# Turning the attention-side x tiles on VectorE by way of DRAM instead of on TensorE, and moving one TensorE wait

## The chip, the core and the metric

The kernel runs on one core of one Trainium2 chip. The metric is the device time of one execution in microseconds (us); smaller is better. The engines of a core work side by side, each through its own list of instructions in order: TensorE (PE in the profile, PEld for its weight loads), VectorE (DVE), ScalarE (ACT), GpSimd (POOL) and SyncE (SP, which here only issues DMAs). They wait for each other on semaphores. Matrix products land in PSUM; everything else lies in SBUF or in DRAM.

## What is computed

The input q has 8 x 512 = 4096 rows (tokens) of 256 numbers. Each row is normalised, and the result is the sum of the row, an attention over 1024 fixed keys, a shared feed-forward block, and two of eight expert blocks chosen per row.

```python
x = L0_attn_q
xn = _layernorm(x, axis=-1)
# attention: 1024 keys, a scale per batch taken from four rows of the batch
scale = q[:, ::step].reshape(b, -1)
qk = jnp.einsum('bsd,btd->bst', q, k)
softmax_qk = jax.nn.softmax(qk * scale[:, None, :], axis=-1)
attn = jnp.einsum('bst,btv->bsv', softmax_qk, v)
# feed-forward: shared block plus the two best of eight experts, hidden size 1024
shared = new_gelu(xf @ Wfc_s + bfc_s) @ Wproj_s + bproj_s
topk_p, topk_i = jax.lax.top_k(jax.nn.softmax(xf @ Wr, axis=-1), 2)
for e in range(8):
    h = new_gelu(xf @ Wfc[e] + bfc[e]) @ Wproj[e] + bproj[e]
    routed = routed + h * gate[:, e:e + 1]
return x + attn + shared + routed
```

## The kernel before

The tokens are worked on in 16 tiles of 256 rows. Every number is kept as a high and a low half-precision part, and each product is three matrix products. A tile that TensorE is to multiply must stand turned, features on the partitions: that is `x_t`, 128 x 1024 for a tile.

The program has four stages, each a fixed order written out by hand for every engine.

1. **Shared block, tiles 0 to 7** (about 7 to 108 us). For tile i TensorE runs `up_shared(i)` (48 products into `ps_h`), the two halves of `down(i - 1)` (24 products each into `ps_v`), and between them the ranking matmuls of tile i, `tr1(i + 1)` (eight transposes of the next tile into `ps_t`) and `router(i + 1)`. ScalarE applies the gelu and makes the high parts; VectorE makes the low parts (`h_split`), normalises the next tile (`xn`), splits it (`x_split`), copies the transposes to `x_t` (`copy_xt`), and does the routing arithmetic (`front_a`, `front_b`). The weights of this stage are split at the start; the low part of the down weights is made by VectorE in two pieces, counted by the semaphore `s_wlo`, and TensorE waits for both ahead of the loop over the tiles, so ahead of `up_shared(1)`.
2. **Attention, 32 steps** (about 118 to 305 us). In step u TensorE transposes the probabilities of query block u, computes the scores of block u + 2, does side work, and multiplies the probabilities of block u - 1 with the values. The side work prepares tiles 8 to 15 for the experts, one tile in three steps, in a PSUM bank borrowed from the values (`side[u % 2]`): in phase 0 the router of tile i - 1, in phase 1 its ranking, in phase 2 the eight transposes of tile i (`tr1_side`). VectorE's step is: finish the block before last, split the probabilities, scale the scores of block u + 2, and then the side work of the phase (0: `xn` of tile i and the routing of tile i - 1; 1: `x_split` of tile i and the ranking of tile i - 1; 2: `copy_xt` of tile i and the statistics of tile i + 1). GpSimd writes the rows of a routed tile to the experts' slots in DRAM (`scatter`, four indirect DMAs) and makes the low parts of the expert weights, which ScalarE scales and SyncE stores and loads 1 MB at a time (`store_job`, `load_job`).
3. **Experts, 40 blocks.** SyncE and ScalarE load a block's rows from the slots as four quarter rows of 128 half-precision numbers (`load_slots`), and VectorE turns them with one 32 x 32 block transpose (`turn_slots`, line 1187).
4. **Shared block, tiles 8 to 15**, with the sums of the routed rows and the stores of the output.

The wait that is moved stands ahead of the loop at the end of the start-up:

```python
            router(1)
            pe.wait_ge(s_wlo, 2)
            for i in range(1, NA):
                up_shared(i, i)
```

## Time and profile before

| | us |
|---|---|
| median of three runs | 775.47 (775.29 to 775.96) |
| profiled execution, its own time | 777.09 |
| its span, first to last instruction | 775.3 |
| TensorE busy | 755.6 (97%) |
| VectorE busy | 467.4 (60%) |
| ScalarE busy | 447.7 (58%) |
| GpSimd busy | 229.7 (30%) |

The profile is of one execution. Its busy shares are means over stages with different limits, so the views used below are those of single stretches: the timeline of an engine (start, length, instruction, how many were merged, and in brackets the idle time before it and what ended it), the list of who waited for whom, and the busy time and granted TensorE clock of stretches.

### The profile page before, as it was taken

What the parts mean: (1) busy time and instruction counts of PE and PEld (TensorE: products, weight loads), DVE (VectorE), ACT (ScalarE), POOL (GpSimd) and SP (SyncE); (2) the same over time, 40 slices, a digit from 0 to 9 for tenths busy, and PEclk for the clock granted to TensorE, in tenths of its full rate; (3) what the DMA queues carried; (4) which work ended last, traced back from release to release, by engine and by line L of the source; (5) the groups of instructions that cost most, each with busy time, mean ns of one, the idle gap of its engine ahead of it and who ended that gap; (6) DMA issues with size and microseconds to landing.
All of it is one profiled execution on the core that took longest, in us unless ns stands there. A gap on an engine that the chain in (4) does not pass through costs nothing.

```text
span 775.3 us, 21328 instructions
## 1 busy us (share of the span) xinstructions
PE 755.6 (97%) x6938; PEld 643.3 (83%) x6938; DVE 467.4 (60%) x1162; ACT 447.7 (58%) x862; POOL 229.7 (30%) x272
## 2 busy tenths in 40 slices
PE   4899999999999999999999999999999999999998
PEld 3688877777777777999899988888888888888887
DVE  5778758878887688445454544444444444436776
ACT  5466447666667784465655655555444555444552
POOL 2254424656566763022122211221221221220000
PEclk9899999999999999999999999999999999999999
DMA  9632321565656867765522567647465647304564
GB/s 307 202 124 98 106 87 56 183 230 214 225 185 232 301 228 251 221 173 128 167 67 68 132 178 213 180 125 216 127 176 159 172 133 216 96 28 143 164 204 151
DMA packets 104669, 129.19 MB, mean 167 GB/s; under 512 B 60240, under 2 KB 86192, under 8 KB 98208
## 3 DMA queue, kind: packets, MB, share of 16 engines
q1 hardware_dynamic: 79504, 106.20, 44.3%
q0 software_dynamic: 6480, 17.77, 6.2%
q10 hardware_dynamic: 18624, 4.46, 2.9%
q8 instruction: 32, 0.52, 0.3%
q14 instruction: 29, 0.24, 0.1%
HBM read 88.27 MB, written 40.13 MB: 166 GB/s over the span
## 4 chain that ended last, share of the span: by engine, by line
PE 89%; DVE 4%; issue 2%; ACT 2%; DMA 1%; SPq 0%; another core or an unknown queue 0%; ACTq 0%; POOL 0%; DVEq 0%; POOLq 0%
PE ps_v L1389 33%; PE ps_h L1369 32%; PE ps_v L1525 10%; PE ps_h L1461 10%; PE ps_t L1475 3%; ACT h L782 1%; DVE h_split L986 1%; DMA x_split<-slots_x 1%; PE ps_t L1318 1%; PE ps_v L1318 0%; DVE xn L948 0%; ACT h_split L788 0%; DMA acc<-in_L_attn_q_dram 0%; DVE v_split L1047 0%
## 5 line engine op out<-in xcount | busy, mean ns | idle before, releaser
L986 DVE TENSOR_TENSOR h_split<-h,h_split 128x512 f16<-128x512 f32 (+1 forms) x224 | 142.7, 642 | 162.4 <-ACT h_split L788 139.0
L782 ACT ACTIVATE h<-ps_h,b_fc 128x256 f32<-128x256 f32 (+1 forms) x320 | 125.7, 443 | 156.5 <-PE ps_h L1369 156.5
L1369 PE MATMUL ps_h<-x_t,w_split 128*128 128x256 f16 (+1 forms) x1920 | 193.3, 261 | 0.4 <-DVE x_t L1187 0.3
L1389 PE MATMUL ps_v<-w_stage,h_split 128*128 128x256 f16 x1704 | 192.6, 273 | 0.3 <-DVE h_split L986 0.3
L1369 PEld LDWEIGHTS ps_h<-x_t,w_split 128*128 128x128 f16 x1920 | 170.3, 98 | 17.9 <-DVE x_t L1187 0.5
L1389 PEld LDWEIGHTS ps_v<-w_stage,h_split 128*128 128x128 f16 x1704 | 166.3, 98 | 19.5 <-issue 0.5
L726 POOL DMA_INDIRECT tokens_y<-prob,to_i x71 | 73.5, 1036 | 326.0 <-DMA tokens_y<-prob,to_i 183.9
L788 ACT CAST h_split<-h 128x512 f16<-128x512 f32 (+1 forms) x224 | 130.7, 584 | 10.1
L782 ACT ACTIVATE h<-ps_h,b_t 128x256 f32<-128x256 f32 x128 | 53.4, 467 | 70.1 <-PE ps_h L1369 66.9
L1369 PE MATMUL ps_h<-x_t,w_shared 128*128 128x256 f16 x756 | 87.4, 276 | 4.0 <-DVE w_shared L1013 4.0
L1525 PE MATMUL ps_v<-v_split,p_t 128*128 128x256 f16 x768 | 88.9, 272 | 0.0
L1461 PE MATMUL ps_h<-k_t,x_t 128*128 128x512 f16 x384 | 88.1, 379 | 0.0
L1389 PE MATMUL ps_v<-w_shared,h_split 128*128 128x256 f16 x768 | 87.6, 273 | 0.0
L1369 PEld LDWEIGHTS ps_h<-x_t,w_shared 128*128 128x128 f16 x756 | 74.5, 99 | 13.6 <-DVE w_shared L1013 4.1
L1389 PEld LDWEIGHTS ps_v<-w_shared,h_split 128*128 128x128 f16 x768 | 74.7, 98 | 8.9
L1525 PEld LDWEIGHTS ps_v<-v_split,p_t 128*128 128x128 f16 x768 | 73.6, 98 | 9.7
L690 POOL DMA_INDIRECT slots_x<-x_split,pos_i x64 | 63.1, 986 | 27.5 <-issue 14.3
L827 ACT ACTIVATE prob<-prob,neg_max 128x1024 f32<-128x1024 f32 x32 | 36.8, 1150 | 58.0 <-DVE neg_max L1085 58.0
L1461 PEld LDWEIGHTS ps_h<-k_t,x_t 128*128 128x128 f16 x384 | 37.6, 98 | 38.1
L1224 DVE SCALAR_TENSOR_TENSOR prob<-ps_v,b_pj 128x256 f32<-128x256 f32 x71 | 29.8, 419 | 54.7 <-PE ps_v L1389 54.4
L1081 DVE CUSTOM_DVE_ANT_0 prob<-ps_h,scale_b 128x1024 f32<-128x1024 f32 x32 | 39.0, 1220 | 20.9 <-PE ps_h L1461 20.9
L1187 DVE STREAM_TRANSPOSE x_t<-x_split 128x1024 f16<-128x1024 f16 (+1 forms) x40 | 44.8, 1119 | 0.9 <-DMA x_split<-slots_x 0.9
(157 smaller groups left out, 591.6 us busy)
## 6 DMA issues: line engine op xcount, KB each, us to landing
w_split<-wpack SPq DMA_DIRECT2D x17, 1024.0 KB, 5.5
w_stage<-wpack SPq DMA_DIRECT2D x17, 1024.0 KB, 5.4
wpack<-w_split SPq DMA_DIRECT2D x8, 1024.0 KB
wpack<-h_split SPq DMA_DIRECT2D x8, 1024.0 KB, 5.0
y_rows<-tokens_y SPq DMA_DIRECT2D x32, 256.0 KB, 3.3
b_pj<-bias_e SPq DMA_DIRECT2D x40, 128.5 KB
w_stage<-in_L_ffn_Wfc_dram SPq DMA_DIRECT2D x4, 1024.0 KB
scale_b<-key_scale SPq DMA_DIRECT2D x8, 512.0 KB, 6.1
```

What stands on the lines that cost most here:

```text
L690: g.indirect_dma_start(slots_x, bass.IndirectOffsetOnAxis(ap=pos_i[par][:, c:c + 1], axis=0), x_split[i % 3][:, a, :], None).then_inc(s_sc ...
L726: g.indirect_dma_start(tokens_y, bass.IndirectOffsetOnAxis(ap=to_i[par][:, a:a + 1], axis=0), y_sb[par][:, a, :], None).then_inc(s_y_out, 16)
L782: ins = nc.scalar.activation(h32[:, hc, 0:n], ps_h[:, hc * TILE:hc * TILE + n], ACT.Gelu_apprx_tanh, bias=bias[:, hc:hc + 1], scale=1.0 / WS)
L788: nc.scalar.copy(h_split[par][:, 0, 2 * b:2 * b + 2, 0:n], h32[:, 2 * b:2 * b + 2, 0:n]).then_inc(s_hhi, 1)
L827: nc.scalar.activation(prob[par][:, :], prob[par][:, :], ACT.Exp, bias=neg_max[par][:, 0:1], accum_out=row_sum[par][:, 0:1]).then_inc(s_ex ...
L986: ve.tensor_tensor(h_split[par][:, 1, 2 * b:2 * b + 2, 0:n], h32[:, 2 * b:2 * b + 2, 0:n], h_split[par][:, 0, 2 * b:2 * b + 2, 0:n], ALU.s ...
L1081: ve.tensor_tensor_reduce(out=prob[par][:, :], in0=ps_h[:, par * KEYS:(par + 1) * KEYS], in1=scale_b[b % 2][:, :], scale=1.0, scalar=-3.0e ...
L1187: ve.transpose(x_t[:, par, :, 0:n].rearrange("p c (b t) -> p b c t", t=32), x_quad[par][:, 0:n // 32, :].rearrange("p b (r c) -> p b c r", ...
L1369: ins = mm(ps_h[:, hc * TILE:hc * TILE + cols], wv[:, wl, c, hc * P:(hc + 1) * P], x[:, xl * DC + c, 0:cols], start=n == 0, stop=n == 3 * ...
L1389: ins = mm(ps_y[a][:, :], h_split[par][:, xl, c, a * P:(a + 1) * P], wv[:, wl, c, :], start=n == 0, stop=n == 3 * HC - 1)
L1461: ins = mm(ps_h[:, lo:lo + 512], x_t[:, i, ql * DC + c, par * P:(par + 1) * P], k_t[:, kl * DC + c, half * 512:(half + 1) * 512], start=n ...
L1525: ins = mm(ps_y[par][:, :], p_t[par][:, pl, c, :], v_split[:, vl, c, :], start=n == 0, stop=n == 3 * KC - 1)
```

## The change

Three things are changed.

- **The turning of tiles 9 to 15.** The eight transposes on TensorE (`tr1_side`) and VectorE's copy of them are gone. SyncE stores the split tile, 256 KB, to a DRAM buffer `x_pass` (phase 1), loads it back in phase 2 as four quarter rows of 64 KB into the buffer of `xn`, and in phase 0 of the next tile VectorE turns it with one block transpose into `x_t` (`turn_pass`).
- **The routing a step later.** Router in phase 1 (was 0), ranking in phase 2 (was 1), the indirect writes of GpSimd at the start of the following phase 0, ahead of the weight work of that step (was behind it in phase 2). The count over all tiles and the first table work move from step 23 to 24, the next table work from 24 to 25.
- **The wait for the low part of the shared down weights** moves from ahead of `up_shared(1)` to ahead of `down(0)`.

```diff
+            def store_pass(i):
+                par = i % 2
+                if passed(i) > 1:
+                    wait_ge(sp, s_pass_in[par], 16 * QUADS * (passed(i) - 1))
+                wait_ge(sp, s_hl, 2 * i)
+                sp.dma_start(rows(x_pass, par * TILE, TILE), x_split[i % 3][:, :, 0:ROW]).then_inc(s_pass_out[par], 16)
+
+            def load_pass(i):
+                par = i % 2
+                wait_ge(sp, s_row_out[par], 16 * (i // 2 + 1))
+                wait_ge(sp, s_pass_out[par], 16 * passed(i))
+                for qd in range(QUADS):
+                    src = x_pass[par * TILE:(par + 1) * TILE, qd * QW:(qd + 1) * QW].rearrange("(b t) f -> t b f", t=32)
+                    sp.dma_start(xn_quad[par][qd * 32:(qd + 1) * 32, :, :], src).then_inc(s_pass_in[par], 16)
...
                 if phase == 1 and i < SHARED:
                     store_row(i)
+                    store_pass(i)
+                if phase == 2 and i < SHARED:
+                    load_pass(i)
...
-                if u == 0:
-                    scatter(NA - 1)
+                if phase == 0 and i - 2 < SHARED:
+                    scatter(i - 2)
...
-                if phase == 2 and i - 1 < SHARED:
-                    scatter(i - 1)
...
             def tables(u):
-                if u == 23:
+                if u == 24:
...
-                if u == 24:
+                if u == 25:
...
+            def turn_pass(i):
+                par = i % 2
+                dve.wait_ge(s_pass_in[par], 16 * QUADS * passed(i))
+                ve.transpose(x_t[:, i, :, :].rearrange("p c (b t) -> p b c t", t=32),
+                             xn_quad[par].rearrange("p b (r c) -> p b c r", r=32)).then_inc(s_xt, 1)
...
-                if phase == 0 and i - 1 < SHARED:
+                if phase == 0 and k and i - 1 < SHARED:
+                    turn_pass(i - 1)
+                if phase == 1 and i - 1 < SHARED:
                     front_a(route=i - 1, bank=side[u % 2])
-                if phase == 1 and i - 1 < SHARED:
+                if phase == 2 and i - 1 < SHARED:
                     front_b(route=i - 1, bank=side[u % 2])
-                if phase == 2 and i < SHARED:
-                    copy_xt(i, bank=side16[u % 2])
...
-            pe.wait_ge(s_wlo, 2)
...
+                if i == 1:
+                    pe.wait_ge(s_wlo, 2)
                 down(i - 1, 1 - i % 2, w_shared[1], (0,))
...
-                if phase == 0 and i - 1 < SHARED:
+                if phase == 1 and i - 1 < SHARED:
                     router(i - 1, bank)
-                if phase == 1 and i - 1 < SHARED:
+                if phase == 2 and i - 1 < SHARED:
                     rank(i - 1, bank)
-                if phase == 2 and i < SHARED:
-                    tr1_side(i, u)
```

TensorE at the end of the start-up, before: the last ranking matmul of tile 0, the router of tile 1 (`ps_t<-wr_s`), the first and second bank of `up_shared(1)` (`ps_h`), each with the semaphores it waits for.

```order
L1355 MATMUL ps_t<-mask_sum,ones_h 128x8
L1341 MATMUL ps_t<-wr_s,x_t 128x16 [waits s_rb,s_xt]
L1341 MATMUL ps_t<-wr_s,x_t 128x16 x7
L1369 MATMUL ps_h<-x_t,w_shared 128x256 [waits s_gelu,s_xt,s_wlo]
L1369 MATMUL ps_h<-x_t,w_shared 128x256 x11
```

The same place in the change, as far as the first half of `down(0)` (`ps_v`).

```order
L1367 MATMUL ps_t<-wr_s,x_t 128x16 [waits s_rb,s_xt]
L1367 MATMUL ps_t<-wr_s,x_t 128x16 x7
L1395 MATMUL ps_h<-x_t,w_shared 128x256 [waits s_gelu,s_xt]
L1395 MATMUL ps_h<-x_t,w_shared 128x256 x11
...
L1415 MATMUL ps_v<-w_shared,h_split 128x256 [waits s_hlo,s_wlo]
L1415 MATMUL ps_v<-w_shared,h_split 128x256 x23
```

The wait for `s_wlo` has moved over 48 products, to an instruction that waits for `s_hlo` in any case.

TensorE in the attention, before, from the scores of a phase 2 to the router of the next phase 0 (`ps_h<-k_t`: scores, `ps_v<-ident_h`: side transposes, `ps_v<-v_split`: values, `ps_t<-ident_f`: probabilities, `ps_v<-wr_s`: router).

```order
L1461 MATMUL ps_h<-k_t,x_t 128x512 x12
L1318 MATMUL ps_v<-ident_h,x_split 128x128 x8
L1525 MATMUL ps_v<-v_split,p_t 128x256 x24
L1475 MATMUL ps_t<-ident_f,prob 128x128 x8
L1461 MATMUL ps_h<-k_t,x_t 128x512 x12
L1341 MATMUL ps_v<-wr_s,x_t 128x16 x8
```

The same place in the change (`ps_v<-mask` and `ps_v<-mask_sum`: ranking).

```order
L1488 MATMUL ps_h<-k_t,x_t 128x512 x12
L1378 MATMUL ps_v<-mask,before 128x8
L1381 MATMUL ps_v<-mask_sum,ones_h 128x8
L1378 MATMUL ps_v<-mask,before 128x8
L1380 MATMUL ps_v<-mask,ones_h 128x8
L1381 MATMUL ps_v<-mask_sum,ones_h 128x8
L1548 MATMUL ps_v<-v_split,p_t 128x256 x24
L1502 MATMUL ps_t<-ident_f,prob 128x128 x8
L1488 MATMUL ps_h<-k_t,x_t 128x512 x12
L1548 MATMUL ps_v<-v_split,p_t 128x256 x24
```

The eight transposes have left TensorE's row, the ranking has moved into phase 2, and phase 0 has no side work.

SyncE in steps 4 to 6, before, with the buffers' numbers (`key_scale<-xn`: one row of a tile; `wpack`: a finished job; `w_stage`: the next job).

```order
L421 DMA key_scale<-xn0 1x512
L416 DMA wpack<-w_split0 128x4096
L407 DMA w_stage0<-in_L0_ffn_Wfc_dram 128x2x1024
L416 DMA wpack<-w_split1 128x4096
L407 DMA w_stage1<-in_L0_ffn_Wfc_dram 128x2x1024
```

The same steps in the change, for tile 10.

```order
L428 DMA key_scale<-xn0 1x512
L436 DMA x_pass<-x_split1 128x2x512
L423 DMA wpack<-w_split0 128x4096
L414 DMA w_stage0<-in_L0_ffn_Wfc_dram 128x2x1024
L444 DMA xn0<-x_pass 32x8x128 x4
L423 DMA wpack<-w_split1 128x4096
```

The store of the tile now stands ahead of the 2 MB of a job, and the four quarter loads behind them.

## Rows read from the trace of the kernel before

**Rows 1.** The page's chain of work that ended last, by engine
```profile
PE 89%; DVE 4%; issue 2%; ACT 2%; DMA 1%; SPq 0%; another core or an unknown queue 0%; ACTq 0%; POOL 0%; DVEq 0%; POOLq 0%
```
**Rows 2.** TensorE's waits: engine, line, releaser, us in total, times, longest
```profile
PE ps_h L1369 <- DVE w_shared L1013: 4.0, 1, 4.0
```
**Rows 3.** TensorE's timeline, 17 to 37 us: start, length, instructions [idle before]
```profile
18.71 0.34 PE L1341 MATMUL ps_t<-wr_s,x_t 128*128 128x16 f16 x8 [0.92 <-DVE slot_of L968]
23.02 7.14 PE L1369 MATMUL ps_h<-x_t,w_shared 128*128 128x256 f16 x48 [3.96 <-DVE w_shared L1013]
30.00 2.78 PE L1389 MATMUL ps_v<-w_shared,h_split 128*128 128x256 f16 x24
...
36.02 5.40 PE L1369 MATMUL ps_h<-x_t,w_shared 128*128 128x256 f16 x48
```
**Rows 4.** Stretches: busy us of PE, PEld, DVE, ACT, POOL; granted clock; DMA, GB/s
```profile
20.00:24.00 4.00, 0.98 (x5) 0.74 (x6) 4.00 (x6) 0.73 (x2) 0.00 (x0) 0.50 0.57 182
```
**Rows 5.** VectorE's timeline, 22 to 36 us
```profile
22.88 1.28 DVE L986 TENSOR_TENSOR h_split<-h,h_split 128x512 f16<-128x512 f32 x2
...
27.32 0.69 DVE L986 TENSOR_TENSOR h_split<-h,h_split 128x512 f16<-128x512 f32 x1 [0.86 <-ACT h_split L788]
27.93 0.73 DVE L948 TENSOR_SCALAR xn<-acc,mean_var,rstd 128x256 f32<-128x256 f32 x2
...
29.80 0.70 DVE L954 TENSOR_TENSOR x_split<-xn,x_split 128x512 f16<-128x512 f32 x1
...
34.08 0.42 DVE L994 SCALAR_TENSOR_TENSOR acc<-ps_v,acc 128x256 f32<-128x256 f32 x1 [0.88 <-PE ps_v L1389]
34.42 0.68 DVE L898 COPY x_t<-ps_t 128x1024 f16<-128x1024 f16 x1
...
35.09 0.17 DVE L968 TENSOR_TENSOR slot_of<-ps_t,region 128x16 f32<-128x16 f32 x1
```
**Rows 6.** ScalarE's timeline, 20 to 33 us
```profile
20.14 0.62 ACT L788 CAST h_split<-h 128x512 f16<-128x512 f32 x1
...
28.97 0.73 ACT L763 CAST x_split<-xn 128x512 f16<-128x512 f32 x1
...
31.86 0.62 ACT L788 CAST h_split<-h 128x512 f16<-128x512 f32 x1
```
**Rows 7.** TensorE's timeline in the attention, 126 to 146 us
```profile
126.20 0.17 PE L1352 MATMUL ps_v<-mask,before 128*128 128x8 f16 x1 [0.49 <-issue]
...
132.55 0.61 PE L1318 MATMUL ps_v<-ident_h,x_split 128*128 128x128 f16 x8
132.99 2.78 PE L1525 MATMUL ps_v<-v_split,p_t 128*128 128x256 f16 x24
...
145.36 0.17 PE L1352 MATMUL ps_v<-mask,before 128*128 128x8 f16 x1
```
**Rows 8.** VectorE's timeline in the attention, 132 to 306 us
```profile
132.89 1.22 DVE L1081 CUSTOM_DVE_ANT_0 prob<-ps_h,scale_b 128x1024 f32<-128x1024 f32 x1 [0.61 <-PE ps_h L1461]
...
134.22 0.68 DVE L898 COPY x_t<-ps_v 128x1024 f16<-128x1024 f16 x1
...
139.42 1.23 DVE L1081 CUSTOM_DVE_ANT_0 prob<-ps_h,scale_b 128x1024 f32<-128x1024 f32 x1 [1.26 <-PE ps_h L1461]
...
144.37 0.48 DVE L1103 SCALAR_TENSOR_TENSOR acc<-ps_v,inv_sum,acc 128x256 f32<-128x256 f32 x1
...
147.56 0.70 DVE L954 TENSOR_TENSOR x_split<-xn,x_split 128x512 f16<-128x512 f32 x1
...
160.60 0.92 DVE L948 TENSOR_SCALAR xn<-acc,mean_var,rstd 128x256 f32<-128x256 f32 x2
...
304.89 1.25 DVE L1187 STREAM_TRANSPOSE x_t<-x_split 128x1024 f16<-128x1024 f16 x1 [0.88 <-DMA x_split<-slots_x]
```
**Rows 9.** SyncE's timeline at 298 us (the first quarter loads)
```profile
298.86 5.49 SPq L526 DMA_DIRECT2D x_split<-slots_x  x8
```
**Rows 10.** Landing of a 1 MB job load (all of line 407)
```profile
DMA to landing us min/median/max: 5.7/7.6/10.6
```

More of the change, by code:

```diff
@@ L89, in moe_attention_block @@
     wpack = dram("wpack", (EXPERTS * P, 4 * 2048), f16)
+    x_pass = dram("x_pass", (2 * TILE, ROW), f16)
     bfct_d = dram("bfct_d", (P, EXPERTS * HC), f32)
@@ L198, in moe_attention_block @@
                   for t in x_split[0:2]]
+        xn_quad = [t[:, :, :].rearrange("p a d -> p (a d)").bitcast(f16).rearrange("p (t n) -> p t n", n=QW) for t in xn]
         w_fc = w_split
@@ L214, in moe_attention_block @@
         side = [ps_v[:, a * 512:(a + 1) * 512] for a in range(2)]
-        side16 = [t.bitcast(f16) for t in side]
         def lg_ps(bank):
@@ L221, in rk_ps @@
             return bank[:, 32:32 + SUB * EXPERTS]
-        cn_ps = side[1][:, 48:48 + EXPERTS]
+        cn_ps = side[0][:, 48:48 + EXPERTS]
         bt_ps = misc[:, 128:128 + EXPERTS * HC + HC]
@@ L232, in moe_attention_block @@
         s_row_out = sem2("s_row_out")
+        s_pass_out = sem2("s_pass_out")
+        s_pass_in = sem2("s_pass_in")
         s_wproj_in = sem("s_wproj_in")
@@ L369, in x_half, with passed @@
             return x_split[i % 3][:, :, 0:ROW].rearrange("p a (f h c) -> p h a f c", h=2, c=DC)[:, hl]
+        def passed(i):
+            return (i - NA - 1) // 2 + 1
         def by_chunk(t):
@@ L760, in split_x_hi @@
                     act.wait_ge(s_scat[1 - par], 64 * ((i - 3) // 2 + 1))
-                    act.wait_ge(s_tr, i - 2)
+                    if i - 3 > NA:
+                        act.wait_ge(s_pass_out[1 - par], 16 * passed(i - 3))
+                    else:
+                        act.wait_ge(s_tr, i - 2)
                 act.wait_ge(s_xn, 2 * i + 2)
@@ L1328, in tr1 @@
                 transpose_quads(x_split[i % 3]).then_inc(s_tr, 1)
-            def tr1_side(i, u):
-                pe.wait_ge(s_hl, 2 * i)
-                pe.wait_ge(s_fin, u - 1)
-                transpose_quads(x_split[i % 3], out=side16[u % 2]).then_inc(s_tr, 1)
             def router(i, bank=misc):
@@ L1481, in side_read @@
                 i = NA + 1 + k
-                if phase == 0 and i - 1 < SHARED:
+                if phase == 1 and i - 1 < SHARED:
                     pe.wait_ge(s_ra, (i - 1) * RA + 1)
-                if phase == 1 and i - 1 < SHARED:
+                if phase == 2 and i - 1 < SHARED:
                     pe.wait_ge(s_rb, (i - 1) * RB + 2)
-                if phase == 2 and i < SHARED:
-                    pe.wait_ge(s_xt, i + 1)
-                if u == 23:
+                if u == 24:
                     pe.wait_ge(s_table, 1)
@@ L1495, in side_work @@
                 bank = side[u % 2]
-                if phase < 2 and i - 1 < SHARED:
+                if phase and i - 1 < SHARED:
                     if u < 2:
@@ L1500, in side_work @@
                         pe.wait_ge(s_fin, u - 1)
-                if phase == 0 and i - 1 < SHARED:
+                if phase == 1 and i - 1 < SHARED:
                     router(i - 1, bank)
-                if phase == 1 and i - 1 < SHARED:
+                if phase == 2 and i - 1 < SHARED:
                     rank(i - 1, bank)
-                if phase == 2 and i < SHARED:
-                    tr1_side(i, u)
-                if u == 23:
+                if u == 24:
                     pe.wait_ge(s_fin, u - 1)
```

## The prediction

> **What bounds the kernel now.** I read the chain of waits first: 89% of it is TensorE's own work [rows 1], so an instruction taken from TensorE shortens the kernel if nothing else is late, and work added elsewhere is free as long as TensorE doesn't wait for it. Next, TensorE's waits: after its first operand the longest by far is one stop of 4.0 us at the start-up, for the low part of the shared down weights [rows 2]. Third, TensorE's timeline at the two places of the change [rows 3, 7]: the reader is to see in the first the 3.96 us of idle time and 48 products of 7.14 us behind it where the same 48 take 5.40 us a tile later, and in the second that one instruction follows the other without a gap. In the attention there is one gap, 0.49 us at 126.20, where the ranking of tile 8 comes before VectorE's mask. The stretch view shows the clock at the stop: 0.50, the lower level (1.2 GHz), in 20 to 24 us, in which TensorE was busy 0.98 of 4 us [rows 4]. Last, VectorE and ScalarE at the same places [rows 5, 6, 8], since they set what TensorE finds ready.
>
> **The moved wait.** The router of tile 1 ends at 18.71 + 0.34 = 19.05 [rows 3], and `up_shared(1)` can follow at once: its input and the gelus of tile 0 are done by then or before each bank needs them (ScalarE ends tile 0 at 20.76 [rows 6], the fourth bank starts some 4 us after 19.05). At either length, 5.40 or 7.14 us, it ends at 24.45 to 26.2 instead of 30.00. `down(0)` waits for the last `h_split` of tile 0, which ends at 22.88 + 1.28 = 24.16 [rows 5]; the weight wait ends before that, so at its new place it costs nothing. Its first half (2.78) is thus done at 27.2 to 29.0, 3.8 to 5.6 us earlier than now, and if nothing else were late the gain would be 3.96 + (7.14 - 5.40) = 5.7 us.
>
> What is late next is `tr1(2)`, the transposes of tile 2. VectorE's list there is not held by TensorE until 27.32 - 0.86 = 26.46 [rows 5], so it does not start earlier. From 26.46: `h_split` 0.69, `xn` 0.73, `h_split` 0.69, and the low part of `x_split` 0.70, the last behind ScalarE's high part (0.73, [rows 6]), which can begin when `xn` is there at about 27.8. That puts the end of `x_split` at 29.3, against 29.80 + 0.70 = 30.50 now. TensorE therefore stands for 0.3 to 2.1 us, turns tile 2 until about 29.9, and ends the second half of `down(0)` at 32.6. The router of tile 2 needs `x_t` and `slot_of`: ScalarE runs its list about 1.1 us earlier than now, so its last high part ends near 31.4 (now 31.86 + 0.62 = 32.48), and behind it VectorE has `h_split` 0.69, the eviction 0.42, the copy 0.68 and `slot_of` with its neighbour 0.2 [rows 5]: 33.3. With 0.2 us of router, `up_shared(2)` starts at 33.5 instead of 36.02 [rows 3]. The gain is **2.5 us**, not 5.7; VectorE is then a few tenths nearer to TensorE than before, for which I take off 0.1: **2.4**. The bounds: if the clock falls in the new stop as it fell in the old one, the second half of `down(0)` (2.78) takes up to 2.6 more (half the clock, twice the 2.6 us at which it leaves the row), of which 0.7 is hidden by `slot_of`, and 0.6 is left of the gain; nothing lets it exceed 2.5 but a shorter VectorE list.
>
> **The turning.** Removed from TensorE: the eight transposes hold its row from 132.55 to 132.99, 0.44 us [rows 7], for each of seven tiles, and all of it lies on the path: 7 x 0.44 = **3.1 us**. The router and the ranking move by a step at the same length, which is nothing, except that the ranking of tile 8 now has a step more for its mask: the gap of **0.5 us** goes (between 0 and 0.5; I take it whole, as no other ranking in this stage waits).
>
> VectorE: the copy of 0.68 goes, a turn of 1.25 comes (the same tile size in the expert stage, [rows 8]), 0.57 more per tile. It idles for the scores 0.61 in phase 2 and 1.26 in phase 0 [rows 8], 1.87 per tile, of which TensorE's shorter row takes 0.44; 0.86 is left, so the turn is hidden. By phase it moves favourably. Phase 0 has 144.37 - (139.42 + 1.23) = 3.7 us of `xn` and routing behind the scores [rows 8]; afterwards it has `xn` (0.92) and the turn (1.25), 2.2. TensorE's side work of phase 1, at 145.36 [rows 7], waits for the block that VectorE finishes at 144.37 + 0.48: 0.5 us of lead now, 1.5 more afterwards, of which I count 1.8 in all.
>
> The page "VectorE: DVE Perf Modes" of the Trainium skill (Rules for kernel authors, with its table of the transpose paths) advises TensorE for a 128x128 transpose into PSUM, and gives 311 ns for one on VectorE. Eight would be 2.5 us by an estimate from that page, which speaks against this change; the trace's turn of the whole tile at 1.25 us [rows 8] is half of it, and the row decides.
>
> DRAM round trip: it has to fit between the end of a tile's split, 147.56 + 0.70 = 148.26, and the point behind the next tile's `xn`, 160.60 + 0.92 = 161.52 [rows 8]: 13.3 us, and with the lead of 1.8 it is 15.1 before TensorE feels it. Its parts on SyncE: wait for the split, store of 256 KB, wait for its landing, four quarter loads. For tiles 9, 11, 13 and 15 these stand alone; for 10, 12 and 14 a finished job of 1 MB and the next job's load of 1 MB go out between. No row shows the pair, so it is bounded: a job's load lands 5.7 to 10.6 us after its issue [rows 10], about 1 us behind the split, with the tile's store ahead of it in those figures; eight quarter loads took at most 304.89 - 298.86 = 6.0 us until the turn [rows 8, 9], half of which is four. If the quarters run out right behind the job's bytes, 1.0 + 7.6 + 1 to 3 = 10 to 12 us; if they start only once the slowest job has landed, 1.0 + 10.6 + 6.0 = 17.6. I take 11, nearest to the median rows, since the quarters are issued while the job still moves: in time, with 2 us over. Behind the waits of SyncE stand the jobs themselves; each is used two steps later at the earliest, and three steps are 145.36 - 126.20 = 19.2 us [rows 7], so that hides it; without this cover ScalarE's scaling of the weights would come late, and the exponentials behind it. GpSimd's indirect writes ahead of its weight work delay a job's store that now waits behind the split anyhow. Cost: 0.
>
> The end of the stage (count and tables a step later) I cost at nothing: the last table steps, 26 and 27, stay where they are, and what moved has a step of slack.
>
> **The rivals.**
> - *The clock falls in the new stop.* For: it fell at the old one [rows 4]. Against: if the 48 products still take 7.14, TensorE reaches the new stop so late that it rests only 0.3 us there. Gain 0.6 + 3.6 = 4.2: 771.3.
> - *VectorE becomes the bound of the attention.* It decides from a turn of 1.25 + 0.86 = 2.1 us on, and at 0.44 more, 2.55, all that leaves TensorE's row is given back per tile: 775.47 - 2.4 - 0.5 = 772.6. For: the turn stands in a phase in which GpSimd works on the weights, where no row shows one. Against: the row of 1.25. The page named above, with its 2.5 us for eight, would put it nearly there.
> - *The quarters come late* (slower). The mechanism is the three tiles whose loads stand behind 2 MB. At 17.6 us they are 2.5 us past the 15.1, TensorE waits at the side work of each, 7.5 us in all, less 6.0: 777.0. The gain is gone from 15.1 + 6.0 / 3 = 17.1 us on. For: each waits for a landing twice. Against: the landing rows' median. The page "DMA: Bandwidth & Descriptors" of the Trainium skill (Specifications) asks for 512 bytes or more per piece for full rate, and the quarters come in pieces of 256; the slot loads of [rows 9] come in the same pieces, so their 6.0 us has that in it.
> - *The start-up gains the full 5.7* because VectorE and ScalarE catch up faster than their rows let me think: 775.47 - 5.7 - 3.6 = 766.2.
>
> **How the numbers follow.** The sum is 2.4 + 3.1 + 0.5 = 6.0 us. The profiled execution took 777.09 with a span of 775.3; 1.6 us lie between it and the median, none of it in the change, so I take the sum from the median: 775.47 - 6.0 = **769.5** (a profile's own time near 771.1). Chances: forecast 0.50, clock 0.25, VectorE 0.10, late quarters 0.10, full start-up 0.05. The range from 768.0 to 773.0 holds the first three; what is left out is 0.15. A difference of 0.2%, 1.55 us, is about what a measurement here tells from no change. Faster by more than that (below 773.9): 0.87, the first three, the last, and little of the late quarters subtracted; within it 0.06, quarters late by a little less than 2.5 us; slower 0.07.
>
> **What would show it.** Start-up: no wait for `w_shared` on TensorE; in its place one ahead of the transposes of tile 2, of 0.3 to 2.1 us, and perhaps one ahead of the router of tile 2; `up_shared(2)` at about 33.5. Attention: three steps 0.44 us shorter than now; no wait of VectorE ahead of its turn, above all for tiles 10, 12 and 14, and no wait of TensorE ahead of a router. The forecast is wrong if the turn waits for its quarters for more than 1 us, if it takes over 2 us, if `up_shared(2)` starts after 35.5, or if a new stop shows up at the first expert block near 300 us, whose slots depend on the last indirect writes.

## Result, and the profile after

| | before | after |
|---|---|---|
| median, us | 775.29 (7 runs) | 772.74 (772.33 to 773.23, 7 runs) |
| ratio to before | | 0.997, 95% interval 0.996 to 0.9981 |
| profiled execution, its own time | 777.09 | 773.19 |
| its span | 775.3 | 771.4 |
| TensorE busy | 755.6 (97%) | 753.5 (98%) |
| VectorE busy | 467.4 (60%) | 475.6 (62%) |

The change makes the kernel 2.55 us faster, where 6.0 were forecast. (One of the seven runs of before, at 1332.02 us, stands apart from the rest, which lie near 775; the ratio is of the others.) Where the missing 3.5 us went is seen by cutting the profiles at three marks that they all have: the second group of 24 products of tile 0 (the start of the last common row before the moved wait), the first transposes of probabilities, and the first products of an expert.

| stretch, us | before | after |
|---|---|---|
| tile 0's 24 products to first probabilities | 14.07 to 118.38: 104.31 | 14.59 to 114.95: 100.36 |
| first probabilities to first expert block | 118.38 to 306.20: 187.82 | 114.95 to 302.47: 187.52 |

The start-up gave something, the attention next to nothing, though its transposes are gone. (The profile of before holds three stops of VectorE ahead of its copies of turned tiles, 5.4 us in all, that no other profile has; so its start-up is some 1.85 us longer than in the run that only turns, below, and its own time lies 1.6 us above the median.)

**Start-up.** TensorE's timeline after; columns as in [rows 3], where the same rows of before stand:

```profile
19.23 0.35 PE L1367 MATMUL ps_t<-wr_s,x_t 128*128 128x16 f16 x8 [0.92 <-DVE slot_of L993]
19.44 5.40 PE L1395 MATMUL ps_h<-x_t,w_shared 128*128 128x256 f16 x48
24.84 2.78 PE L1415 MATMUL ps_v<-w_shared,h_split 128*128 128x256 f16 x24
...
29.87 0.64 PE L1349 MATMUL ps_t<-ident_h,x_split 128*128 128x128 f16 x8 [2.14 <-DVE x_split L979]
30.34 4.45 PE L1415 MATMUL ps_v<-w_shared,h_split 128*128 128x256 f16 x24
34.60 0.38 PE L1367 MATMUL ps_t<-wr_s,x_t 128*128 128x16 f16 x8
```

The wait of 3.96 us is gone and the 48 products behind it take 5.40 instead of 7.14. In its place stands a stop of 2.14 us ahead of the transposes of tile 2, and the same 24 products that took 2.78 at 24.84 take 4.45 at 30.34. The stretch view (columns as in [rows 4]) shows the clock there: TensorE was busy 2.13 of 4 us, and the granted clock, a mean over each stretch, was 0.90 and 0.67, so for part of each it stood at the lower of its two levels (1.2 and 2.4 GHz):

```profile
28.00:32.00 4.00, 2.13 (x20) 1.82 (x21) 2.41 (x5) 3.45 (x7) 2.70 (x3) 0.90 0.56 167
32.00:36.00 4.00, 4.00 (x33) 3.04 (x31) 3.44 (x15) 0.00 (x0) 2.04 (x2) 0.67 0.98 340
```

**Attention.** TensorE's list of waits from 15 to 305 us (what waited, for what; us in all, times, longest):

```profile
PE ps_v L1378 <- DVE acc L1128: 3.1, 6, 0.8
PE ps_t L1349 <- DVE x_split L979: 2.3, 2, 2.1
PE ps_t L1367 <- DVE slot_of L993: 0.9, 1, 0.9
PE ps_t L1349 <- DVE k_t L1076: 0.3, 1, 0.3
```

The first line is new: six times the ranking (L1378) waits for VectorE to finish a block of attention (L1128), since the ranking's PSUM bank is that block's. The 3.1 us count only the idle time. Counted from the start of the scores to the start of the ranking, which is 2.59 us where nothing waits, the six cost 0.42, 0.95, 0.69, 0.66, 0.67 and 0.68, 4.1 us in all. On the other side stand about 3.9: seven blocks of three steps that are 0.46 shorter wherever nothing waits (18.57 instead of 19.03, below), and 0.66 for the gap at tile 8. So the attention gives back all that the forecast had gained there, 3.1 and 0.5; that the idle time is 3.1 too is chance. The stretch is 0.30 shorter, and before has a stop of 0.31 us ahead of the first expert block that the changed kernel lacks. One of the six, on TensorE, VectorE and GpSimd:

```profile
182.69 2.75 PE L1488 MATMUL ps_h<-k_t,x_t 128*128 128x512 f16 x12
185.97 0.18 PE L1378 MATMUL ps_v<-mask,before 128*128 128x8 f16 x1 [0.53 <-DVE acc L1128]
```

```profile
175.62 1.24 DVE L1218 STREAM_TRANSPOSE x_t<-xn 128x1024 f16<-128x1024 f16 x1
...
180.60 0.15 DVE L1110 TENSOR_SCALAR neg_max<-row_max 128x1 f32<-128x1 f32 x1
180.68 2.98 DVE L979 TENSOR_TENSOR x_split<-xn,x_split 128x512 f16<-128x512 f32 x1
183.58 0.18 DVE L937 TENSOR_REDUCE logits<-ps_v 128x16 f32<-128x32 f32 x1
...
185.43 0.48 DVE L1128 SCALAR_TENSOR_TENSOR acc<-ps_v,inv_sum,acc 128x256 f32<-128x256 f32 x1
```

```profile
177.90 0.96 POOL L715 DMA_INDIRECT slots_x<-x_split,pos_i  x1 [0.30 <-issue]
178.88 2.14 POOL L701 TENSOR_TENSOR h_split<-h,h_split 128x1024 f16<-128x1024 f32 x1
180.98 2.13 POOL L701 TENSOR_TENSOR w_split<-w_stage,w_split 128x1024 f16<-128x1024 f32 x1
```

The turn takes 1.24 us, as read from the expert stage [rows 8]. What is late is another instruction: the low part of `x_split`, 0.70 us in [rows 8], takes 2.98. It starts at 180.68, inside the first of two weight pieces that GpSimd runs back to back (178.88 to 183.11), and ends 0.55 us behind the second. They stand so because the change put the four indirect writes (172 to 179 us) ahead of the weight piece of phase 0, which then meets that of phase 1. Behind it VectorE has the routing block (183.58 to 185.43, also moved into this phase), then the finish, then TensorE's ranking. By operation, from 120 to 290 us (count: shortest, median, longest in ns):

```profile
L979 DVE TENSOR_TENSOR x_split<-xn,x_split x7: 706/2955/2979, 124.5 to 238.5; 128x512 f16<-128x512 f32 x7
L1218 DVE STREAM_TRANSPOSE x_t<-xn x7: 1235/1240/1251, 136.8 to 251.6; 128x1024 f16<-128x1024 f16 x7
```

### The profile page after: what moved, and what is told of

The parts are those of the page before. It is cut to its first block, busy times and chain, and to the rows that moved or that the text cites. A ratio compares the mean times of both kernels' runs of the same rounds, so it can differ in the third digit from the quotient of the medians.

```text
span 771.4 us, 21270 instructions
## 1 busy us (share of the span) xinstructions
PE 753.5 (98%) x6882; PEld 640.0 (83%) x6882; DVE 475.6 (62%) x1162; ACT 447.0 (58%) x862; POOL 231.4 (30%) x272
## 4 chain that ended last, share of the span: by engine, by line
PE 88%; DVE 7%; DMA 1%; issue 1%; SPq 1%; ACT 0%; DVEq 0%; POOL 0%; ACTq 0%; POOLq 0%
PE ps_v L1415 35%; PE ps_h L1395 33%; PE ps_v L1548 8%; PE ps_h L1488 8%; PE ps_t L1502 3%; DVE x_split L979 2%; DMA xn<-x_pass 1%; DVE prob L1106 1%; PE ps_t L1349 1%; DVE h_split L1011 0%; DVE top_i L946 0%; DVE acc L1128 0%; DMA acc<-in_L_attn_q_dram 0%; SPq L444 0%; DVE v_split L1072 0%
## 5 line engine op out<-in xcount | busy, mean ns | idle before, releaser
L1415 PE MATMUL ps_v<-w_shared,h_split 128*128 128x256 f16 x768 | 89.3, 276 | 0.0
```

Of the source, the lines that this page charges most:

```text
L1415: ins = mm(ps_y[a][:, :], h_split[par][:, xl, c, a * P:(a + 1) * P], wv[:, wl, c, :], start=n == 0, stop=n == 3 * HC - 1)
```

## The experiments

**Theory:** the moved wait earns all of the gain; the turning is cheap, but the new place of GpSimd's indirect writes makes its weight pieces stand beside `x_split`'s low part, and TensorE waits for that. **Rivals:** the routing block alone makes phase 1 too long; or VectorE has no room for the turn at all. Medians below stand against those of before on the same chip (775.2 to 775.4).

### Each half alone

`e1_wait_only`, on the kernel before:

```diff
             router(1)
-            pe.wait_ge(s_wlo, 2)
...
+                if i == 1:
+                    pe.wait_ge(s_wlo, 2)
                 down(i - 1, 1 - i % 2, w_shared[1], (0,))
```

> The kernel before with nothing but the TensorE wait moved (the turning stays on TensorE). Theory: the start-up is where the change's gain comes from. In the changed kernel the first probability transposes stand at 114.95 us instead of 118.38, so this kernel should take 775.3 - 3.4 = about 771.9 us, with up_shared of tile 1 some 19 us into the span, and an attention of the old length (187.5 to 187.9 us from the first probabilities to the first expert block). Rival: part of the 3.4 us belongs to the other half of the change (VectorE's stops of 1.7 to 1.8 us ahead of its copies of the turned tiles vanished there too); then this kernel keeps those stops and ends at 772.5 to 773.5 us.

772.70 us, ratio 0.9969 (0.9958 to 0.9981). `e2_turn_only` is the changed kernel with those lines put back:

> The changed kernel with the TensorE wait put back where it was: only the turning by VectorE and the later routing. Theory: in the attention the transposes' 7 x 0.44 us are nearly all given back in a new wait ahead of the ranking (3.1 us in six waits), so this kernel should stand within 0.2% of the kernel before: 774.5 to 775.5 us, with the same six waits. Forecast of the prediction for this part alone: 3.6 us faster, 771.7 us; what would bring that out is that the waits come only from the shifted start.

775.46 us, ratio 1.0004 (0.9996 to 1.0013). Its list of waits in the attention:

```profile
PE ps_v L1378 <- DVE acc L1128: 2.2, 5, 0.8
PE ps_v L1367 <- DVE acc L1128: 0.9, 1, 0.9
```

So the moved wait is worth 2.56 us (interval 1.5 to 3.3) and the turning nothing. The second line has another cause than the first: in tile 12 VectorE waited 2.68 us for the quarter rows, whose turn began at 199.87, 14.0 us behind the end of that tile's split (185.91), and TensorE felt 0.85 of it. That is the prediction's rival of the late quarters, at one tile. The first run ended where its rival said, not at 771.9, but not by the rival's cause: VectorE's three stops are gone from it, so they belonged to the one profile of before. From tile 0's 24 products to the first probabilities it took 14.24 to 114.56, 100.32 us, the changed kernel 100.36, the run without the moved wait 14.76 to 117.22, 102.46.

### GpSimd's order

`e3_scatter_ph1`, on the changed kernel:

```diff
-                if phase == 0 and i - 2 < SHARED:
-                    scatter(i - 2)
                 for n in range(JOBS):
...
                             split_w_lo(n + 2, half)
+                if phase == 1 and i - 2 < SHARED:
+                    scatter(i - 2)
```

> The changed kernel with GpSimd's indirect row writes behind the weight piece of phase 1, not ahead of that of phase 0, so that two weight pieces no longer stand back to back. Theory: the low part of x_split takes up to 2.98 us instead of 0.70 because a weight piece of GpSimd runs beside it; here the pieces start with each block and end before it, so it should take 0.70 us each time, VectorE finishes 2 us earlier in phase 1, the TensorE waits ahead of the ranking (0.51 to 0.79 us, six times) go, and the time falls by about 3 us, to 769.5 to 770.3 us. Rival 1: the routing block in the same phase (1.9 us) makes VectorE late by itself; then the waits stay above 0.3 us and the time at 772 to 773 us. Rival 2: the indirect writes now end later and hold up something else (the second weight piece, or x_split of the tile that takes their buffer); then a new wait of VectorE or ScalarE appears and the time is 771 us or more.

770.02 us, ratio 0.9934 (0.9921 to 0.9947). `x_split` is back at its length (by operation), the six waits are gone, and the attention takes 115.04 to 299.60, 184.56 us:

```profile
L979 DVE TENSOR_TENSOR x_split<-xn,x_split x7: 698/702/703, 124.6 to 235.2; 128x512 f16<-128x512 f32 x7
```

That rules out the rival of the routing block, which is still in phase 1. But the run moved two things, pieces and writes. `e5_short_pieces` leaves the order of the change alone and shortens the pieces: it leaves out the low parts of the experts' weights for all but 64 of each 1024 columns (two memsets, not shown, fill the rest with zeros once).

```diff
-                g.tensor_tensor(dst[:, 2048 + at:3072 + at], src[:, at:at + 1024], dst[:, at:at + 1024],
+                g.tensor_tensor(dst[:, 2048 + at:2112 + at], src[:, at:at + 64], dst[:, at:at + 64],
```

> The changed kernel with its order as it is, but each weight piece of GpSimd works on 64 of its 1024 columns (the low parts of the experts' weights are left out for the rest, which two memsets fill with zeros once); the indirect row writes stay where the change put them. The run with the indirect writes moved (770.02 us) changed two things at once, where the weight pieces stand and where the indirect writes stand; this one takes the pieces' length alone away. Theory, that the weight pieces stretch x_split's low part: it takes 0.70 us each time, the six waits ahead of the ranking go, and the time is 769.5 to 770.3 us. Rival, that the indirect writes ahead of phase 0's piece stretch it (they stand beside VectorE in both cases): x_split stays above 1.5 us and the time at 772 to 773 us.

768.89 us, ratio 0.9917 (0.9903 to 0.993): `x_split` 698/702/704 ns, no wait of TensorE from 114 to 310 us. So it is the pieces that stretch it and not the indirect writes; the run is better than expected by about the wait of 0.94 us of the run with the writes moved, shown next, which is gone here too.

One wait was left in the run with the writes moved. VectorE, GpSimd and TensorE there:

```profile
259.98 4.13 DVE L992 TENSOR_TENSOR mask_sum<-mask_sum,mask 128x8 f16<-128x8 f16 x1
```

```profile
259.85 4.22 POOL L701 TENSOR_TENSOR h_split<-h,h_split 128x1024 f16<-128x1024 f32 x2
```

```profile
265.60 0.18 PE L1533 MATMUL ps_v<-mask_sum,ones_h 128*128 128x8 f16 x1 [0.94 <-DVE acc L1128]
```

An addition on 128 x 8 elements lasts as long as two weight pieces. `e9_last_pieces` adds a wait to the run with the writes moved:

```diff
                             wait_ge(pool, s_fin, u - 1)
+                            if u == 23:
+                                wait_ge(pool, s_rb, SHARED * RB)
                             split_w_lo(n + 2, half)
```

> The run with the indirect writes moved (770.02 us), with GpSimd's two weight pieces of block 23 held back until VectorE's routing block there is through. In that run a VectorE addition on 128 x 8 elements (mask_sum, L992) took 4.13 us, from 259.98 to 264.11, beside two GpSimd pieces back to back from 259.85 to 264.07, and TensorE waited 0.94 us for what stands behind it. Theory: the addition, with 1/64 of x_split's elements, is held for as long as GpSimd's pieces run and not slowed by its own size; here it takes 0.15 to 0.2 us, the wait of 0.94 us goes and the time is 769.0 to 769.4 us. Rival: the two pieces, 1.5 us later, hold an instruction of the next block instead (phase 0's table work), and a wait of 0.5 to 1 us stands one block on; 769.7 to 770.3 us.

768.63 us, ratio 0.9921 (0.9907 to 0.9935), and TensorE waits nowhere from 114 to 310 us. The same addition (two lines further down in this kernel):

```profile
259.45 0.16 DVE L994 TENSOR_TENSOR mask_sum<-mask_sum,mask 128x8 f16<-128x8 f16 x1
```

0.16 instead of 4.13 us with nothing else changed on VectorE: the addition was held, not slowed. It gained 1.39 us where 0.6 to 1.0 was expected. From the first probabilities to the first expert block the two profiles take 184.56 and 183.39 us, so 1.17 of it lies where the wait was; the 0.2 that is left is within the scatter of the runs.

The control, `e8_before_ph1`, has the same place for the writes in the kernel before:

> The kernel before with nothing but GpSimd's indirect row writes behind the weight piece of phase 1, as in the run of 770.02 us. Theory: that place is worth its 2.7 us only where VectorE is late in phase 1; before the change TensorE stands still nowhere in the attention, so here the normalisation (up to 2.02 us for a pair beside GpSimd's pieces) shrinks to 0.74 us and the time doesn't move: 774.8 to 775.7 us. Rival: GpSimd's order is a gain of its own, whatever turns the tiles; then 772.5 to 773.5 us.

776.12 us, ratio 1.0014 (1.0005 to 1.0023): not faster, rather 0.9 us slower. The normalisation did shrink (406/410/414 ns, up to 1821 in before), and TensorE did not need it. The slowing is a stop that was 0.31 us in before, ahead of the first expert block:

```profile
304.61 1.59 PE L1367 MATMUL ps_h<-x_t,w_split 128*128 128x256 f16 x13 [1.32 <-DVE x_t L1185]
```

What lengthens it is not shown. The last indirect write is issued by 281.14, some 16 us ahead of the first loads of rows (297.23), so it isn't the writes by themselves. Counted from the first probabilities, the slot table that these loads read is ready 0.97 us later than in before; in the chain of instructions behind it one took 2.16 us instead of 1.41, beside GpSimd's pieces, and one waited 1.15 us for ScalarE instead of 0.63.

So neither the theory's "same" nor the rival's gain: GpSimd's order gained only together with the turning.

### How much room VectorE has

`e4_rank_late` lets TensorE ask later, with GpSimd's order as changed:

```diff
-                side_work(u)
+                if u % 3 < 2 or not u:
+                    side_work(u)
                 if u:
                     values(u - 1)
+                    if u % 3 == 2:
+                        side_work(u)
```

> The changed kernel with the ranking matmuls behind the values of the block before instead of ahead of them, so that TensorE asks for VectorE's finish 2.6 us later; GpSimd's order is as in the changed kernel. Theory: VectorE's lateness in phase 1 then costs TensorE nothing at that place, though x_split's low part still takes up to 3 us; since VectorE is busy 16.9 to 17.0 us of each 19 us, it has the 2 us to spare, and the waits of 3.1 us in all shrink below 1 us: 770 to 771 us. Rival: VectorE with the blocked 2.3 us is itself the bound (18.6 us of work in the tile of 19.28 at 166 to 185 us); then TensorE waits elsewhere, ahead of the scores or the transposes, and the time stays at 772 to 773 us.

772.55 us (772.33 to 774.78), ratio 0.9969 (0.9958 to 0.998): nothing gained, as the rival said. Its cause, VectorE itself as the bound, is not shown. In its profile, the slowest of its runs and 2.2 us above the median, `x_split` takes even longer and the wait stands at the router:

```profile
L979 DVE TENSOR_TENSOR x_split<-xn,x_split x7: 716/3201/3740, 124.2 to 240.2; 128x512 f16<-128x512 f32 x7
```

```profile
PE ps_v L1367 <- DVE acc L1128: 3.2, 2, 1.8
```

Each of the two waits (1.36 and 1.83 us) follows one of VectorE for quarter rows, of tiles 12 and 14 (1.49 and 2.22 us). At tile 12 they came 12.8 us behind the held split, so here too the late quarters are a rival. Why the median gains nothing stays open.

`e7_turn_twice`, on the run with the writes moved:

```diff
-                ve.transpose(x_t[:, i, :, :].rearrange("p c (b t) -> p b c t", t=32),
-                             xn_quad[par].rearrange("p b (r c) -> p b c r", r=32)).then_inc(s_xt, 1)
+                for n in range(2):
+                    if n:
+                        dve.wait_ge(s_again, i - NA)
+                    ve.transpose(x_t[:, i, :, :].rearrange("p c (b t) -> p b c t", t=32),
+                                 xn_quad[par].rearrange("p b (r c) -> p b c r", r=32)
+                                 ).then_inc(s_xt if n else s_again, 1)
```

> The run with the indirect writes moved (770.02 us), with each tile turned twice by VectorE (7 x 1.3 us of work more in phase 0). The prediction held that VectorE has 0.86 us left per tile and becomes the bound from a turn of 2.1 us on. Theory: in that kernel VectorE is busy 16.0 of each 19 us, about 3 us short of it, and phase 0 has room for it as phase 1 had not for 2.3 us more only because the routing block (1.9 us) stands there too; no new wait in most tiles, 770.0 to 770.7 us. Rival, the prediction's: beyond 2.1 us TensorE waits, 7 x 0.4 us or more: 772.8 us or above.

775.94 us, ratio 1.0011 (1.0002 to 1.002): 5.9 us more than with one turn, all of it in the attention (114.50 to 304.96, 190.46 us). The theory of this run was wrong, the prediction's rival holds, and the price is higher than it said. TensorE's waits in the attention, and one of them on VectorE and TensorE:

```profile
PE ps_v L1372 <- DVE acc L1129: 4.4, 5, 1.6
PE ps_v L1538 <- DVE acc L1129: 1.6, 1, 1.6
```

```profile
173.59 1.21 DVE L1107 CUSTOM_DVE_ANT_0 prob<-ps_h,scale_b 128x1024 f32<-128x1024 f32 x1
...
174.93 0.73 DVE L974 TENSOR_SCALAR xn<-acc,mean_var,rstd 128x256 f32<-128x256 f32 x2
175.58 2.52 DVE L1222 STREAM_TRANSPOSE x_t<-xn 128x1024 f16<-128x1024 f16 x2
178.02 0.44 DVE L1129 SCALAR_TENSOR_TENSOR acc<-ps_v,inv_sum,acc 128x256 f32<-128x256 f32 x1
```

```profile
178.52 0.36 PE L1372 MATMUL ps_v<-wr_s,x_t 128*128 128x16 f16 x8 [0.85 <-DVE acc L1129]
```

The 5.9 us are 0.84 for each of seven tiles, but as a mean: the waits are 0.17 to 1.59 us, the longest at tile 12, where VectorE had first waited 0.60 us for quarter rows. In the steady part three steps take 19.61 us (158.91 to 178.52) instead of 18.57, so TensorE felt 1.04 of the second turn's 1.25 us. By an estimate from these figures, 0.2 to 0.4 us was the room that one turn leaves. VectorE's 16.0 us busy in 19 do not show that: its idle time for scores in the run with one turn is 10.3 us in all (16 times, between 114 and 300 us), about 1.0 in three steps; most of the rest are gaps between small dependent instructions; and what is idle in another phase doesn't help, since each block's finish stands behind the phase's work.

### The start-up's new stop

`e6_down_whole`, on the run with the writes moved, fills the stop ahead of tile 2's transposes (2.13 us in that run) with the other half of `down(0)`:

```diff
+                if i == 1:
+                    down(0, 0, w_shared[1], (1,))
                 rank(i)
                 tr1(i + 1)
-                down(i - 1, 1 - i % 2, w_shared[1], (1,))
+                if i > 1:
+                    down(i - 1, 1 - i % 2, w_shared[1], (1,))
```

> The run with the indirect writes moved (770.02 us), and in the start-up both halves of tile 0's down projection ahead of tile 1's ranking and tile 2's transposes, instead of one half on each side. Theory: the moved wait left a stop of 2.14 us ahead of tile 2's transposes, and the down half behind it took 4.45 instead of 2.78 us at a fallen clock; with 2.6 us of work put into that stop it shrinks to a wait for VectorE's copy (evict 0.5 us, copy 0.7, slot_of 0.6 us: 1.2 to 1.8 us ahead of the router), the down half takes 2.78 us, and up_shared of tile 2 starts 2 to 2.8 us earlier than at 34.83: 767.2 to 768.2 us. Rival 1: the stop moves behind the down half with its old length and the clock falls there too; 769 to 770 us. Rival 2: TensorE is no longer what the start-up hangs on, VectorE's evictions and splits are; up_shared of tile 2 starts earlier, but the first probabilities stand within 0.5 us of the old place and the time is 769.5 to 770.2 us.

770.56 us, ratio 0.9938 (0.9924 to 0.9951), a little above the range of rival 1 (769 to 770), but its mechanism is what the trace shows. The stop stands one step on, and the clock falls there (granted 0.78 and 0.80 in 32 to 40 us):

```profile
24.64 5.40 PE L1415 MATMUL ps_v<-w_shared,h_split 128*128 128x256 f16 x48
30.01 0.62 PE L1349 MATMUL ps_t<-ident_h,x_split 128*128 128x128 f16 x8
33.55 0.34 PE L1367 MATMUL ps_t<-wr_s,x_t 128*128 128x16 f16 x8 [2.92 <-DVE slot_of L993]
33.75 7.07 PE L1395 MATMUL ps_h<-x_t,w_shared 128*128 128x256 f16 x48
```

`e10_copy_early` moves VectorE's copy as well, and `e11_both` adds the wait of `e9_last_pieces`:

```diff
                 front_b(split=i + 1)
...
+                if i == 1:
+                    copy_xt(2)
+                    front_b(route=1)
                 split_h(i, i % 2, banks=(2, 3))
                 evict_shared(i - 1, i - 1, part=0)
-                copy_xt(i + 1)
-                front_b(route=i)
+                if i > 1:
+                    copy_xt(i + 1)
+                    front_b(route=i)
```

> The run with both halves of tile 0's down projection ahead of tile 2's transposes (770.56 us), and VectorE's copy of tile 2's transposes and tile 1's routing block ahead of its last two splits of tile 1's h, which there waited 0.62 and 0.70 us for ScalarE and held the copy from 30.5 to 32.57. Theory: the stop of 2.92 us ahead of tile 2's router then shrinks to 1.3 to 1.6 us, up_shared of tile 2 starts near 32.1 instead of 33.75 and takes 5.4 instead of 7.07 us; the first probabilities come 2.5 to 3 us earlier: 767.4 to 768.2 us. Rival: the split of h that now stands later holds tile 1's down projection or ScalarE's next gelu, and half or more is given back: 769 us or more.

> Both of the edits of the two runs beside it. They lie 220 us apart and touch different work, so the theory adds them: 766.5 to 767.4 us, 1.1% under the kernel before. Rival: what the start gains is taken back by the attention, where VectorE or the quarter rows are then late; in that case the first probabilities stand 2.5 us earlier and the stretch from there to the first expert block is longer by as much.

768.74 us (0.9924, 0.9911 to 0.9938) and 768.27 us (0.991, 0.9895 to 0.9925). `up_shared(2)` and `up_shared(3)` in the run with the early copy, and in `e9_last_pieces`, which lacks it:

```profile
31.34 5.40 PE L1399 MATMUL ps_h<-x_t,w_shared 128*128 128x256 f16 x48
...
44.55 5.40 PE L1399 MATMUL ps_h<-x_t,w_shared 128*128 128x256 f16 x48
```

```profile
34.33 5.40 PE L1397 MATMUL ps_h<-x_t,w_shared 128*128 128x256 f16 x48
...
45.59 4.64 PE L1397 MATMUL ps_h<-x_t,w_shared 128*128 128x256 f16 x41
```

Counted from tile 0's 24 products (13.78 and 14.97), tile 2 starts 1.8 us earlier (17.56 against 19.36), tile 3 no longer does (30.77 against 30.62): the rival's way, at a price between its 769 and the theory's 768.2. What the early copy may keep is the clock: the mean granted clock is 0.999 or 1.0 in all five executions of this run and all four of `e11_both`, but in three of five of `e9_last_pieces`. The two edits together miss the theory's 766.5 to 767.4; 768.27 is the fastest kernel here, 7.1 us under before, with 768.63 close by.

## Why the prediction was right or wrong

The time of 772.74 lies inside the range, near its upper end, and within 0.2 us of the VectorE rival's 772.6. That nearness is luck: the rival asked for a turn of 2.1 us or more, and the turn took 1.24.

- **The moved wait, 2.4 us: right**, 2.56 alone (interval 1.5 to 3.3). The new stop, forecast 0.3 to 2.1 us ahead of tile 2's transposes, was 2.14, at the end of its range. The clock did fall in it in the profile (4.45 for 2.78), and `up_shared(2)` started at 34.83 instead of 33.5; in the profiles with the same stop and no fall it starts near 34.3, with tile 0's 24 products 0.7 to 1.0 us later than in before, so the working of the step holds. By the mark the fall cost 0.8 us (100.36 against 99.55 us in `e9_last_pieces`), but the profiles without it also start those 24 products later. From the start of the span the first probabilities stand at 114.56 to 115.04 with it and 114.43 to 114.52 without, 0.04 to 0.6 us apart. Either way it is not the 1.8 of the rival.
- **"All of it lies on the path: 7 x 0.44 = 3.1 us": right of TensorE, given back at the ranking.** Three blocks take 18.57 us with the writes moved (174.24 to 192.81), against 19.03 in before (164.38 to 183.41). With the pieces out of the way (`e9_last_pieces`) the change gains 6.75 us where 6.0 were forecast, so the other terms of the sum hold together.
- **"GpSimd's indirect writes ahead of its weight work ... Cost: 0": this is the step that failed.** I looked for who waits for GpSimd's results and found nobody in a hurry; nobody waited for them. The cost came by another way, to whoever runs beside GpSimd: two weight pieces back to back held the low part of `x_split` for 2.98 us instead of 0.70, and TensorE waited ahead of the ranking six times, 3.1 us of idle time. By the medians the step cost 2.7 us with the writes where the change puts them (772.74 to 770.02), and 3.9 to 4.1 with the last wait as well (768.89 and 768.63). The sign was in the trace of before: one normalisation took 1.82 us beside a GpSimd piece where others take 0.41, of which [rows 8] has a pair at 0.92, and I took that for VectorE's own length. A plainer one is a scan on 128 x 8 elements, on VectorE and GpSimd before:

```profile
273.85 4.09 DVE L1140 TENSOR_TENSOR_SCAN ends<-one_row,pair 128x8 f32<-128x8 f32 x1
```

```profile
273.67 4.24 POOL L676 TENSOR_TENSOR w_split<-w_stage,w_split 128x1024 f16<-128x1024 f32 x2
```

- **"0.86 is left, so the turn is hidden": right of the turn, wrong as a measure.** One turn at 1.24 us is hidden, but with some 0.2 to 0.4 us left, not 0.86, and only in its own phase. The lead of 1.8 us was worked out for TensorE's side work of phase 1, which indeed did not wait. For the ranking in phase 2, which stands behind VectorE's phase 1, no lead was worked out; that phase received the routing block, and it was the one that ran late.
- **The gap of 0.5 us at tile 8: gone**, as forecast.
- **Round trip, taken as 11 us: mis-sized, and in time for TensorE.** VectorE waited for quarters once, 1.6 us at tile 12, and TensorE felt nothing. So one of the prediction's signs of being wrong, a wait of the turn of more than 1 us, did come. That tile's split ended late, at 183.66, and the quarters were there at 196.54, 12.9 us later; but with the writes moved its split ended at 180.08 and the quarters came at 194.14, 14.1 us later, so the late split alone isn't the reason. Over the profiles in which the turn waited, the trip took 12.8 to 14.4 us, against the 11 taken and the 15.1 allowed; in `e2_turn_only` TensorE felt 0.85 us of it.
- **End of stage at 0: right here**, no stop at the first expert block; the control shows that one can turn up there (1.32 us); its cause stays open.

The Trainium skill, page "SBUF — State Buffer", section "Who interferes with whom", says that a VectorE instruction with two inputs in SBUF contends with a GpSimd instruction that reads SBUF; by the section "Summary: rules for kernel authors" of the same page, the later of the two is held until the other ends. The trace agrees: 0.70 us becomes 2.98 and ends behind GpSimd's piece. In these traces VectorE's instruction was held for two pieces in a row (4.13 us beside 4.22).

## What to carry to other kernels

When a change moves work on an engine that nobody waits for, look at what will stand beside it, not only at who waits: an instruction of another engine that lengthens there is a cost of the move. Scan a profile for operations whose longest is several times the median, and ask what ran at that time. Measure room by block and by phase, from the waits, not from busy shares: this VectorE was busy 84% of the time, and of 1.25 us more in 19 TensorE felt 1.04.

## What was not expected

- A VectorE addition on 128 x 8 elements took 4.13 us beside two GpSimd subtractions back to back, and 0.16 us without them; it did not get in between the two. Beside indirect writes being issued, `x_split` keeps its 0.70 us (179.38 us in the run with the writes moved, the first write at 179.18).
- The same stop of 2.1 us in the start-up is followed by a granted clock of 0.66 to 0.78 from 32 to 36 us in some profiles (after, `e1`, `e3`) and of 1.00 in others (`e5`, `e7`, `e9`). The three without the fall are those that begin tile 0's 24 products latest (14.80 to 15.04 us, against 14.24 to 14.70); whether that decides it is not shown.
